# Adaptive layer norm feed-forward on eight cores: loads on two queues, 128-column variance matmuls, one square root

## The chip, the cores and the metric

The kernel runs on all 8 cores of one Trainium2 chip. Each core takes two of the sixteen batches; the cores share nothing and don't talk to each other. The time is that of the slowest core, in microseconds on the device. TensorE (PE) does the matmuls, VectorE (DVE), ScalarE (ACT) and GpSimd (POOL) the rest, and SyncE (SP) issues DMAs; ACT can issue DMAs too.

## The reference

A modulated and demodulated projection of x, and then three layers of a network whose weights are booleans read as +1 and -1. The result is added to x.

```python
ys = y * scale                                   # y: cond (16, 256), scale = 1/16
d = rsqrt(einsum('bi,io->bo', ys * ys, weight * weight) + 1e-8)
h = einsum('bsi,io->bso', x * ys[:, None, :], weight) * d[:, None, :]
h = concatenate([h, -h], axis=-1)                # (16, 256, 512)
h = relu(s0 * (h @ pm1(k0))) * 2                 # k0 (512, 1024)
h = relu(s1 * (h @ pm1(k1))) * 2                 # k1 (1024, 1024)
out = x + s2 * (h @ pm1(k2))                     # k2 (1024, 256)
```

x is (16, 256, 256), weight (256, 256), all float32.

## The kernel before, in words

Everything is held with features on the 128 partitions, so that a core's 2 x 256 rows are 512 columns (ROWS). A feature dimension of 256 is two tiles (KD), one of 1024 eight (KH). The order on each engine is written out by hand, with semaphores between the engines; no scheduler moves anything.

**Loads (L138 to L149).** SP issues all of them on one queue: `small` in two parts (the first holds the upper half of `weight`, cond and the scales; the second the lower half of `weight`), interleaved with the two feature tiles of x's batch 0 (L141), then x's batch 1 (L142), k0 in two parts (L145), k1 in four (L148) and k2 (L149).

**Wake (L293 to L297).** PE runs 22 matmuls of constants, waits for the first part of `small`, and runs 3 more.

**Variance (L304 to L311).** For each feature tile kt, two matmuls (one for each output tile m) of w2, the squares of the weights that ACT makes at L190, with ys2, which has two columns, one for each batch. They sum into two different banks, two columns each. `variance(0)` comes ahead of the projections, `variance(1)` between the first tile's and the second's.

**Projection (L299 to L302).** The fp32 matmul of modulated weights (w_mod, L220) with x, 256 columns, for batch b, output tile m and input tile kt. Batch 0 goes tile by tile as x arrives (L315 to L323), then batch 1 (L326 to L329). An fp32 matmul shows as two instructions in the profile: 8 projections are 16 rows, 4 variance matmuls 8.

**Demodulation.** ACT takes two square roots (L196), one for each m, and DVE turns them into 1/sqrt with one Newton step (L234 to L245). ACT then scales each projection out of its bank into h0's high part (L203), DVE writes the rest as the low part (L257).

**Layers.** Each layer's input is such a pair of high and low parts (fp32r), so each weight is used twice. k0 is folded on DVE (L251): tiles 0 and 1 before the low parts of the projection, tiles 2 to 7 after them. Layer 1 does its output tiles 0 and 1 by batch and part (L340, 16 matmuls of 256 columns), the rest and layers 2 and 3 at L352, 200 matmuls in all. POOL turns k1 and k2 into weights (L176, L180). Each layer's results leave PSUM through ACT and DVE; the last goes through DVE to the output (L288, L154).

Of the kernel before, what the change touches and what calls it, by code (L numbers as in the profile page):

```python
# [16 lines left out]
P = 128  # L17
BATCH, SEQ, D = 16, 256, 256
HID = 1024
EPS = 1e-8  # L20
MOD_SCALE = D ** -0.5
B = BATCH // CORES
ROWS = B * SEQ
KD, KH = D // P, HID // P
BANKS = 8
WAKE = 22, 3
SPLIT_M = 2
K0_LOADS, K1_LOADS = 2, 4

# [1 line left out]
FIRST = SCALES + 3  # L31
# [7 lines left out]
def build(nc, x, small, k0, k1, k2, out):  # L39
# [5 lines left out]
    with ctx:  # L45
# [3 lines left out]
        def sem(name):  # L49
            return ctx.enter_context(nc.semaphore(name))  # L50
# [49 lines left out]

        def var_bank(m):

            return bank[KD * m][:, 0:B]

        def of_tile(t, m):
            return t[:, m * B:(m + 1) * B]

        def cols(b):
            return slice(b * SEQ, (b + 1) * SEQ)
# [2 lines left out]
            return t.rearrange("p (b s) -> p b s", b=B)  # L112

        w_in, k2_in = [sem(f"w_in{kt}") for kt in range(KD)], sem("k2_in")
        x0_in, x1_in = [sem(f"x0_in{kt}") for kt in range(KD)], sem("x1_in")
        k0_in = [sem(f"k0_in{i}") for i in range(K0_LOADS)]
        k1_in = [sem(f"k1_in{i}") for i in range(K1_LOADS)]

# [16 lines left out]
        @block.sync  # L135
        def _(sp):

            for kt in range(KD):  # L138
                a, z = (FIRST, SMALL) if kt else (0, FIRST)
                sp.dma_start(small_sb[:, a:z], small[:, a:z]).then_inc(w_in[kt], 16)  # L140
                sp.dma_start(x_sb[:, 0, kt], x[:, 0, kt]).then_inc(x0_in[kt], 16)  # L141
            sp.dma_start(x_sb[:, 1], x[:, 1]).then_inc(x1_in, 16)  # L142
            n = KH // K0_LOADS
            for i in range(K0_LOADS):
                sp.dma_start(k0_sb[:, i * n:(i + 1) * n], k0[:, i * n:(i + 1) * n]).then_inc(k0_in[i], 16)  # L145
            n = KH // K1_LOADS
            for i in range(K1_LOADS):
                sp.dma_start(k1_sb[:, i * n:(i + 1) * n], k1[:, i * n:(i + 1) * n]).then_inc(k1_in[i], 16)  # L148
            sp.dma_start(k2_sb[:], k2).then_inc(k2_in, 16)  # L149


            for i, (m, a, z) in enumerate(PIECES):
                sp.wait_ge(y_made, i + 1)
                sp.dma_start(out[:, m, a:z], y_sb[:, m, a:z]).then_inc(y_stored, 16)  # L154
            sp.wait_ge(y_stored, 16 * len(PIECES))
# [26 lines left out]
        @block.scalar  # L182
        def _(act):

            act.activation(root[:, 0:1], idle[:, 0:1], ACT.Sqrt).then_inc(root_table, 1)


            for kt in range(KD):
                act.wait_ge(w_in[kt], 16)
                act.activation(w2[:, kt], w(kt), ACT.Square).then_inc(w2_made, 1)  # L190

            act.wait_ge(eps_made, 1)
            act.wait_ge(root_table, 1)
            for m in range(KD):
                act.wait_ge(var_summed, m + 1)
                act.activation(of_tile(root, m), var_bank(m), ACT.Sqrt, bias=eps[:]).then_inc(root_made, 1)  # L196


            act.wait_ge(demod_made, 1)
            for b in range(B):  # L200
                for m in range(KD):
                    act.wait_ge(proj_done, KD * b + m + 1)
                    act.activation(h0[0][:, m, cols(b)], proj_bank(b, m), ACT.Copy,  # L203
                                   scale=demod[:, m * B + b:m * B + b + 1]).then_inc(h0_high, 1)


            for m in range(KH):
                act.wait_ge(h1_summed, m + 1)
                act.activation(h1[0][:, m], bank[m][:], ACT.Relu).then_inc(h1_high, 1)  # L209
            for m in range(KH):  # L210
                act.wait_ge(h2_summed, m + 1)
                act.activation(h2[0][:, m], bank[m][:], ACT.Relu).then_inc(h2_high, 1)  # L212

        @block.vector
        def _(dve):
# [7 lines left out]
            dve.scalar_tensor_tensor(ys2[:], small_sb[:, COND:SCALES], MOD_SCALE ** 2, small_sb[:, COND:SCALES],  # L223
                                     ALU.mult, ALU.mult).then_inc(ys2_made, 1)
            modulate(0, 0)
            modulate(1, 0)
            dve.wait_ge(w_in[1], 16)
            modulate(0, 1)
            modulate(1, 1)

            dve.wait_ge(root_made, KD)
            dve.reciprocal(rough[:], root[:]).then_inc(demod_steps, 1)  # L234
            for m in range(KD):
                dve.tensor_scalar(of_tile(var, m), var_bank(m), EPS, None, ALU.add).then_inc(var_made, 1)
            dve.wait_ge(demod_steps, 1)
            dve.wait_ge(var_made, KD)
            dve.wait_ge(gain_steps, 4)
            dve.scalar_tensor_tensor(step_a[:], rough[:], -0.5, var[:], ALU.mult, ALU.mult).then_inc(demod_steps, 1)  # L240
            dve.tensor_scalar(rough_gain[:], rough[:], gain[:], None, ALU.mult).then_inc(demod_steps, 1)
# [49 lines left out]
        def _(pe):  # L291
# [12 lines left out]
            def variance(kt):  # L304

                pe.wait_ge(w2_made, kt + 1)
                for m in range(KD):
                    mm = pe.matmul(var_bank(m), w2[:, kt, m * P:(m + 1) * P], ys2[:, kt * B:(kt + 1) * B],  # L308
                                   start=(kt == 0), stop=(kt == KD - 1))
                    if kt == KD - 1:  # L310
                        mm.then_inc(var_summed, 1)  # L311

            pe.wait_ge(ys2_made, 1)
            variance(0)
            for kt in range(KD):  # L315
                pe.wait_ge(x0_in[kt], 16)
                pe.wait_ge(w_mod_made[0], kt + 1)
                for m in range(KD):
                    mm = project(0, m, kt)
# [1 line left out]
                        mm.then_inc(proj_done, 1)  # L321
                if kt + 1 < KD:
                    variance(kt + 1)  # L323
            pe.wait_ge(x1_in, 16)
            pe.wait_ge(w_mod_made[1], KD)
            for m in range(KD):  # L326
                for kt in range(KD):
# [82 lines left out]
```

## Time and profile before

| | us |
|---|---|
| median of 3 runs | 61.8 (61.55 to 61.81) |
| span of the profiled execution, slowest core | 59.3 |
| span of its quickest core | 56.1 |
| PE busy | 55.5 (94% of the span) |
| L352 on the chain that ended last | 42.2 |
| L301 (projection) busy on PE | 6.9 |

The profiled execution has no time of its own beside its span; the spans run from a core's first to its last instruction, and the device time of the runs is 2.5 us longer than the longest of them. Times in the rows are us from the start of the core's span unless they are marked ns. PE's busy share is high throughout because each matmul's record overlaps the next, so it doesn't tell at which rate PE works. PEclk is the clock that the throttle granted, as a share.

### The profile page before, as it was taken

How to read it: one execution, taken by the hardware profiler on the slowest of the kernel's cores; microseconds unless marked ns; L12 is line 12 of the kernel's file. 1: busy time of each engine (PE TensorE's matmuls, PEld its weight loads, DVE VectorE, ACT ScalarE, POOL GpSimd, SP SyncE). 2: the span in 40 equal slices, each digit the busy share in tenths (PEclk: the TensorE clock that was granted, in tenths of full speed). 3: DMA queues.
4: the chain of work that ended last, by engine and by line, in shares of the span. 5: the costliest groups of instructions: out<-in, count | busy, mean ns of one | idle time of the engine just before them, and what ended most of it. 6: DMA issues, size and time to landing. Idle time of an engine off the chain costs nothing.

```text
span 59.3 us, 672 instructions; the slowest of 8 cores (56.1 to 59.3 us)
## 1 busy us (share of the span) xinstructions
PE 55.5 (94%) x265; PEld 46.7 (79%) x265; DVE 20.2 (34%) x43; ACT 14.2 (24%) x26; POOL 14.3 (24%) x20
## 2 busy tenths in 40 slices
PE   4999999999999999999999999999999999999910
PEld 5968788897788888888888888888888888899900
DVE  0042259169999950401304022040310404042130
ACT  5422225334665700404012040210403004000000
POOL 1053000999999995000000000000000000000000
PEclk9999999999999999999999999999999999999999
DMA  0697999880000000000000000000000000003302
GB/s 0 171 64 140 272 329 221 249 311 15 0 0 11 0 0 0 0 0 0 0 0 0 0 0 0 0 0 0 0 0 11 0 0 0 0 0 130 126 10 88
DMA packets 2162, 3.18 MB, mean 54 GB/s; under 512 B 240, under 2 KB 1008, under 8 KB 2160
## 3 DMA queue, kind: packets, MB, share of 16 engines
q1 hardware_dynamic: 2160, 3.15, 20.0%
q8 instruction: 2, 0.03, 0.2%
HBM read 2.63 MB, written 0.52 MB: 53 GB/s over the span
## 4 chain that ended last, share of the span: by engine, by line
PE 79%; DMA 9%; DVE 3%; SPq 2%; ACT 1%; issue 1%
PE bank L352 71%; DMA x_sb<-in_x_dram 9%; PE bank L301 8%; DVE wt L251 2%; SPq L140 1%; ACT h_hi L203 1%; DVE y_sb L288 1%; DVE h_lo L257 1%; SPq L141 1%
## 5 line engine op out<-in xcount | busy, mean ns | idle before, releaser
L352 PE MATMUL bank<-h_hi,wt 128*128 128x512 f32 (+1 forms) x100 | 23.8, 373 | 0.1
L352 PE MATMUL bank<-h_lo,wt 128*128 128x512 f32 (+1 forms) x100 | 23.7, 372 | 0.0
L352 PEld LDWEIGHTS bank<-h_hi,wt 128*128 128x128 f32 x100 | 17.8, 188 | 3.6 <-DVE wt L251 0.3
L352 PEld LDWEIGHTS bank<-h_lo,wt 128*128 128x128 f32 x100 | 17.8, 188 | 3.3
L276 DVE SCALAR_TENSOR_TENSOR h_lo<-bank,h_hi 128x512 fp32r<-128x512 f32 x8 | 5.5, 692 | 23.3 <-ACT h_hi L212 23.3
L176 POOL TENSOR_SCALAR wt<-k_sb,twice_sign,minus_sign 128x1024 fp32r<-128x1024 uint8 x8 | 10.8, 1363 | 5.5 <-DMA k_sb<-in_k_dram 5.5
L212 ACT ACTIVATE h_hi<-bank 128x512 fp32r<-128x512 f32 x8 | 4.8, 599 | 24.2 <-PE bank L352 24.2
L301 PE MATMUL bank<-x_sb,w_mod 128*128 128x256 f32 x16 | 6.9, 607 | 0.1
L301 PEld LDWEIGHTS bank<-x_sb,w_mod 128*128 128x128 f32 x16 | 4.8, 317 | 1.2 <-DMA x_sb<-in_x_dram 0.2
L209 ACT ACTIVATE h_hi<-bank 128x512 fp32r<-128x512 f32 x8 | 4.7, 598 | 3.2 <-PE bank L352 1.9
L272 DVE SCALAR_TENSOR_TENSOR h_lo<-bank,h_hi 128x512 fp32r<-128x512 f32 x8 | 4.9, 678 | 0.0
L251 DVE TENSOR_TENSOR wt<-k_sb 128x256 fp32r<-128x256 uint8 x8 | 4.3, 600 | 0.3 <-DMA k_sb<-in_k_dram 0.3
L288 DVE SCALAR_TENSOR_TENSOR y_sb<-bank,small_sb,x_sb 128x256 f32<-128x256 f32 (+1 forms) x3 | 1.7, 573 | 4.9 <-PE bank L352 4.9
L294 PE MATMUL bank<-const-bfloat16-1.0 128*128 128x128 bf16 x22 | 2.5, 309 | 0.8 <-PEq L402 0.8
L294 PEld LDWEIGHTS bank<-const-bfloat16-1.0 128*128 128x128 bf16 x22 | 2.3, 143 | 0.7 <-issue 0.7
L203 ACT ACTIVATE h_hi<-bank,demod 128x256 fp32r<-128x256 f32 x4 | 1.9, 475 | 3.2 <-PE bank L301 3.2
L257 DVE SCALAR_TENSOR_TENSOR h_lo<-bank,demod,h_hi 128x256 fp32r<-128x256 f32 x4 | 1.9, 482 | 1.8 <-ACT h_hi L203 1.8
L308 PEld LDWEIGHTS bank<-ys,w 128*128 128x128 f32 x8 | 2.0, 327 | 0.5 <-issue 0.3
L180 POOL TENSOR_SCALAR wt<-k_sb 128x2048 fp32r<-128x2048 uint8 x1 | 1.9, 1893 | 0.0
L308 PE MATMUL bank<-ys,w 128*128 128x2 f32 x8 | 1.8, 334 | 0.0
L220 DVE TENSOR_SCALAR w_mod<-small_sb 128x256 f32<-128x256 f32 x4 | 1.2, 350 | 1.7 <-DMA small_sb<-in_small_dram 1.7
L190 ACT ACTIVATE w<-small_sb 128x256 f32<-128x256 f32 x2 | 0.8, 417 | 3.0 <-DMA small_sb<-in_small_dram 3.0
(27 smaller groups left out, 10.9 us busy)
## 6 DMA issues: line engine op xcount, KB each, us to landing
k_sb<-in_k_dram SPq DMA_DIRECT2D x7, 256.0 KB, 7.6
x_sb<-in_x_dram SPq DMA_DIRECT2D x2, 128.0 KB, 4.0
x_sb<-in_x_dram SPq DMA_DIRECT2D x1, 256.0 KB, 5.5
out_dram<-y_sb SPq DMA_DIRECT2D x1, 256.0 KB, 2.0
out_dram<-y_sb SPq DMA_DIRECT2D x2, 128.0 KB, 2.0
small_sb<-in_small_dram SPq DMA_DIRECT2D x1, 131.5 KB, 2.5
small_sb<-in_small_dram SPq DMA_DIRECT2D x1, 128.0 KB, 4.0
```

The costliest lines, as they stand in the source:

```text
L176: pool.tensor_scalar(wt1[:, m], k1_sb[:, m], twice_sign1[:], minus_sign1[:], ALU.mult, ALU.add).then_inc(wt1_made, 1)
L203: act.activation(h0[0][:, m, cols(b)], proj_bank(b, m), ACT.Copy, scale=demod[:, m * B + b:m * B + b + 1]).then_inc(h0_high, 1)
L209: act.activation(h1[0][:, m], bank[m][:], ACT.Relu).then_inc(h1_high, 1)
L212: act.activation(h2[0][:, m], bank[m][:], ACT.Relu).then_inc(h2_high, 1)
L251: dve.tensor_tensor(wt0[:, m], k0_sb[:, m, 0], k0_sb[:, m, 1], ALU.subtract).then_inc(wt0_made, 1)
L257: dve.scalar_tensor_tensor(h0[1][:, m, cols(b)], proj_bank(b, m), demod[:, m * B + b:m * B + b + 1], h0[0][:, m, cols(b)].bitcast(fp32), A ...
L272: dve.scalar_tensor_tensor(h1[1][:, m], bank[m][:], 0.0, h1[0][:, m].bitcast(fp32), ALU.max, ALU.subtract).then_inc(h1_split, 1)
L276: dve.scalar_tensor_tensor(h2[1][:, m], bank[m][:], 0.0, h2[0][:, m].bitcast(fp32), ALU.max, ALU.subtract).then_inc(h2_split, 1)
L294: pe.matmul(bank[1][:, 0:P], idle, idle, start=True, stop=True)
L301: return pe.matmul(proj_bank(b, m), w_mod[:, b, kt, m * P:(m + 1) * P], x_sb[:, b, kt], start=(kt == 0), stop=(kt == KD - 1))
L308: mm = pe.matmul(var_bank(m), w2[:, kt, m * P:(m + 1) * P], ys2[:, kt * B:(kt + 1) * B], start=(kt == 0), stop=(kt == KD - 1))
L352: mm = pe.matmul(sums, weights[kt], h[part][:, kt, a:z], start=(part == 0 and kt == 0), stop=(part == 1 and kt == kts - 1))
```

## The change

The loads are issued from two engines. SP issues the first part of `small`, then both tiles of x's batch 0 as one DMA with one semaphore, then k0, k1 and k2. ACT issues the second part of `small` and x's batch 1, ahead of its table load. PE waits for the whole of batch 0 before its first projection.

The variance matmuls have 128 columns: ys2's two columns of a tile, repeated 64 times by a stride of zero. Both output tiles sum into one bank, 128 columns each, of which the first two are read. One semaphore step tells that they are done. One square root on ACT and one addition on DVE then take all four columns, through an access pattern over both groups. The wake has 4 matmuls in its second part instead of 3, and DVE modulates tile 1 of batch 0 before tile 0 of batch 1.

```diff
-WAKE = 22, 3
+WAKE = 22, 4
+WIDE = P
...
         def var_bank(m):
 
-            return bank[KD * m][:, 0:B]
+            return bank[0][:, m * WIDE:(m + 1) * WIDE]
+
+        var_sums = bank[0][:, 0:KD * WIDE].rearrange("p (m w) -> p m w", m=KD)[:, :, 0:B]
...
-            for kt in range(KD):
-                a, z = (FIRST, SMALL) if kt else (0, FIRST)
-                sp.dma_start(small_sb[:, a:z], small[:, a:z]).then_inc(w_in[kt], 16)
-                sp.dma_start(x_sb[:, 0, kt], x[:, 0, kt]).then_inc(x0_in[kt], 16)
-            sp.dma_start(x_sb[:, 1], x[:, 1]).then_inc(x1_in, 16)
+            sp.dma_start(small_sb[:, 0:FIRST], small[:, 0:FIRST]).then_inc(w_in[0], 16)
+            sp.dma_start(x_sb[:, 0], x[:, 0]).then_inc(x_in[0], 16)
...
+            act.dma_start(small_sb[:, FIRST:SMALL], small[:, FIRST:SMALL]).then_inc(w_in[1], 16)
+            act.dma_start(x_sb[:, 1], x[:, 1]).then_inc(x_in[1], 16)
             act.activation(root[:, 0:1], idle[:, 0:1], ACT.Sqrt).then_inc(root_table, 1)
...
-            for m in range(KD):
-                act.wait_ge(var_summed, m + 1)
-                act.activation(of_tile(root, m), var_bank(m), ACT.Sqrt, bias=eps[:]).then_inc(root_made, 1)
+            act.wait_ge(var_summed, 1)
+            act.activation(by_tile(root), var_sums, ACT.Sqrt, bias=eps[:]).then_inc(root_made, 1)
...
             modulate(0, 0)
-            modulate(1, 0)
             dve.wait_ge(w_in[1], 16)
             modulate(0, 1)
+            modulate(1, 0)
             modulate(1, 1)
...
-            for m in range(KD):
-                dve.tensor_scalar(of_tile(var, m), var_bank(m), EPS, None, ALU.add).then_inc(var_made, 1)
+            dve.tensor_scalar(by_tile(var), var_sums, EPS, None, ALU.add).then_inc(var_made, 1)
...
+                ys2_wide = ys2[:, None, kt * B:(kt + 1) * B].broadcast_to([P, WIDE // B, B])
                 for m in range(KD):
-                    mm = pe.matmul(var_bank(m), w2[:, kt, m * P:(m + 1) * P], ys2[:, kt * B:(kt + 1) * B],
-                                   start=(kt == 0), stop=(kt == KD - 1))
-                    if kt == KD - 1:
-                        mm.then_inc(var_summed, 1)
+                    mm = pe.matmul(var_bank(m), w2[:, kt, m * P:(m + 1) * P], ys2_wide,
+                                   start=(kt == 0 and m == 0), stop=(kt == KD - 1), skip_group_check=True)
+                if kt == KD - 1:
+                    mm.then_inc(var_summed, 1)
...
             variance(0)
+            pe.wait_ge(x_in[0], 16)
             for kt in range(KD):
-                pe.wait_ge(x0_in[kt], 16)
                 pe.wait_ge(w_mod_made[0], kt + 1)
```

On SP, at the start of the program, before the change (small_sb holds the weights, and the last figure is the elements of a partition):

```order
1 L140 DMA small_sb<-in_small_dram 128x263
2 L141 DMA x_sb<-in_x_dram 128x256
3 L140 DMA small_sb<-in_small_dram 128x256
4 L141 DMA x_sb<-in_x_dram 128x256
5 L142 DMA x_sb<-in_x_dram 128x512
6 L145 DMA k_sb<-in_k_dram 128x2048 x2
7 L148 DMA k_sb<-in_k_dram 128x2048 x4
8 L149 DMA k_sb<-in_k_dram 128x2048
```

and after it:

```order
1 L141 DMA small_sb<-in_small_dram 128x263
2 L142 DMA x_sb<-in_x_dram 128x512
3 L145 DMA k_sb<-in_k_dram 128x2048 x2
4 L148 DMA k_sb<-in_k_dram 128x2048 x4
5 L149 DMA k_sb<-in_k_dram 128x2048
```

Batch 0 of x is one DMA, k0 comes right behind it, and two DMAs have left the queue. They are at the start of ACT, which before reads

```order
0 L182 UNCONDITIONAL_BRANCH [waits barrier_Pool_Activation_PE_DVE_SP_release]
1 L185 ACT_TABLE_LOAD
2 L185 ACTIVATE root<-const-bfloat16-1.0 128x1
3 L190 ACTIVATE w<-small_sb 128x256 [waits w_in0]
4 L190 ACTIVATE w<-small_sb 128x256 [waits w_in1]
5 L196 ACTIVATE root<-bank,eps 128x2 [waits var_summed,root_table,eps_made]
6 L196 ACTIVATE root<-bank,eps 128x2 [waits var_summed]
```

and after:

```order
0 L182 UNCONDITIONAL_BRANCH [waits barrier_Pool_Activation_PE_DVE_SP_release]
1 L185 DMA small_sb<-in_small_dram 128x256
2 L186 DMA x_sb<-in_x_dram 128x512
3 L187 ACT_TABLE_LOAD
4 L187 ACTIVATE root<-const-bfloat16-1.0 128x1
5 L192 ACTIVATE w<-small_sb 128x256 [waits w_in0]
6 L192 ACTIVATE w<-small_sb 128x256 [waits w_in1]
7 L197 ACTIVATE root<-bank,eps 128x4 [waits var_summed,root_table,eps_made]
```

Both issues stand ahead of the table load and of the squares of the weights (L192), and one square root is left. On PE, from the wake to the projections of batch 0 (w_mod are the modulated weights), before:

```order
2 L297 MATMUL bank<-const-bfloat16-1.0 128x128 [waits w_in0]
3 L297 MATMUL bank<-const-bfloat16-1.0 128x128 x2
4 L308 MATMUL bank<-ys,w 128x2 [waits w2_made,ys2_made]
5 L308 MATMUL bank<-ys,w 128x2
6 L301 MATMUL bank<-x_sb,w_mod 128x256 [waits w_mod_made0,x0_in0]
7 L301 MATMUL bank<-x_sb,w_mod 128x256
8 L308 MATMUL bank<-ys,w 128x2 [waits w2_made]
9 L308 MATMUL bank<-ys,w 128x2
10 L301 MATMUL bank<-x_sb,w_mod 128x256 [waits w_mod_made0,x0_in1]
```

and after:

```order
2 L297 MATMUL bank<-const-bfloat16-1.0 128x128 [waits w_in0]
3 L297 MATMUL bank<-const-bfloat16-1.0 128x128 x3
4 L309 MATMUL bank<-ys,w 128x128 [waits w2_made,ys2_made]
5 L309 MATMUL bank<-ys,w 128x128
6 L301 MATMUL bank<-x_sb,w_mod 128x256 [waits w_mod_made0,x_in0]
7 L301 MATMUL bank<-x_sb,w_mod 128x256
8 L309 MATMUL bank<-ys,w 128x128 [waits w2_made]
9 L309 MATMUL bank<-ys,w 128x128
10 L301 MATMUL bank<-x_sb,w_mod 128x256 [waits w_mod_made0]
```

The order of the matmuls is the same; the variance has 128 columns, and the wait for the second half of x stands ahead of the first projection.

## Rows read from the trace of the kernel before

**Rows 1.** Spans of two cores and their mean granted clock.

```profile
core 0: 56.1 us, clock 1.000
...
core 5: 59.3 us, clock 1.000
```

**Rows 2.** Chain that ended last, core 5: start us, us, what.

```profile
2.09 5.30 DMA x_sb<-in_x_dram
...
12.32 0.48 ACT h_hi L203
...
12.84 0.48 DVE h_lo L257
13.32 0.97 DVE wt L251
...
14.33 42.22 PE bank L352 x200
```

**Rows 3.** The same chain on core 0.

```profile
9.46 1.92 PE bank L340 x16
11.38 41.95 PE bank L352 x200
```

**Rows 4.** PE in order of time, core 5: start us, us, instructions.

```profile
3.27 0.50 PE L297 MATMUL bank<-const-bfloat16-1.0 128*128 128x128 bf16 x3
3.81 0.98 PE L308 MATMUL bank<-ys,w 128*128 128x2 f32 x4
4.66 2.05 PE L301 MATMUL bank<-x_sb,w_mod 128*128 128x256 f32 x4
6.50 0.85 PE L308 MATMUL bank<-ys,w 128*128 128x2 f32 x4
7.44 4.85 PE L301 MATMUL bank<-x_sb,w_mod 128*128 128x256 f32 x12
```

**Rows 5.** The same: core 0 (three rows), core 1, core 3.

```profile
3.48 0.72 PE L308 MATMUL bank<-ys,w 128*128 128x2 f32 x4
4.06 1.11 PE L301 MATMUL bank<-x_sb,w_mod 128*128 128x256 f32 x4
...
6.62 2.84 PE L301 MATMUL bank<-x_sb,w_mod 128*128 128x256 f32 x12
...
6.92 3.67 PE L301 MATMUL bank<-x_sb,w_mod 128*128 128x256 f32 x12
...
7.03 5.29 PE L301 MATMUL bank<-x_sb,w_mod 128*128 128x256 f32 x12
```

**Rows 6.** SP's issues in order of time, core 5.

```profile
2.56 0.43 SPq L142 DMA_DIRECT2D x_sb<-in_x_dram  x1
3.03 0.90 SPq L145 DMA_DIRECT2D k_sb<-in_k_dram  x2
```

**Rows 7.** Issue to landing, core 5: L141 (x2), L142 (x1), L145 (x2).

```profile
DMA to landing us min/median/max: 2.8/4.0/5.3
...
DMA to landing us min/median/max: 5.5/5.5/5.5
...
DMA to landing us min/median/max: 5.9/6.0/6.1
```

**Rows 8.** By stretch, core 5: the last columns are PEclk, DMA share, GB/s.

```profile
4.00:5.00 1.00, 1.00 0.27 49
...
8.00:9.00 1.00, 1.00 0.98 354
```

**Rows 9.** ACT and DVE in order of time, core 5.

```profile
0.72 1.28 ACT L185 ACT_TABLE_LOAD   x1 [0.72 <-PEq L402]
...
8.76 0.47 ACT L203 ACTIVATE h_hi<-bank,demod 128x256 fp32r<-128x256 f32 x1 [1.10 <-PE bank L301]
8.98 0.76 DVE L251 TENSOR_TENSOR wt<-k_sb 128x256 fp32r<-128x256 uint8 x2 [0.34 <-DMA k_sb<-in_k_dram]
...
9.65 0.89 DVE L257 SCALAR_TENSOR_TENSOR h_lo<-bank,demod,h_hi 128x256 fp32r<-128x256 f32 x2
```

More of the change, by code:

```diff
@@ L101, in var_bank, with by_tile @@
         def var_bank(m):
-            return bank[KD * m][:, 0:B]
-        def of_tile(t, m):
-            return t[:, m * B:(m + 1) * B]
+            return bank[0][:, m * WIDE:(m + 1) * WIDE]
+        var_sums = bank[0][:, 0:KD * WIDE].rearrange("p (m w) -> p m w", m=KD)[:, :, 0:B]
+        def by_tile(t):
+            return t.rearrange("p (m b) -> p m b", m=KD)
         def cols(b):
@@ L114, in build @@
         w_in, k2_in = [sem(f"w_in{kt}") for kt in range(KD)], sem("k2_in")
-        x0_in, x1_in = [sem(f"x0_in{kt}") for kt in range(KD)], sem("x1_in")
+        x_in = [sem(f"x_in{b}") for b in range(B)]
         k0_in = [sem(f"k0_in{i}") for i in range(K0_LOADS)]
@@ L225, in _ @@
             modulate(0, 0)
-            modulate(1, 0)
             dve.wait_ge(w_in[1], 16)
             modulate(0, 1)
+            modulate(1, 0)
             modulate(1, 1)
-            dve.wait_ge(root_made, KD)
+            dve.wait_ge(root_made, 1)
             dve.reciprocal(rough[:], root[:]).then_inc(demod_steps, 1)
-            for m in range(KD):
-                dve.tensor_scalar(of_tile(var, m), var_bank(m), EPS, None, ALU.add).then_inc(var_made, 1)
+            dve.tensor_scalar(by_tile(var), var_sums, EPS, None, ALU.add).then_inc(var_made, 1)
             dve.wait_ge(demod_steps, 1)
-            dve.wait_ge(var_made, KD)
+            dve.wait_ge(var_made, 1)
             dve.wait_ge(gain_steps, 4)
@@ L323, in _ @@
                     variance(kt + 1)
-            pe.wait_ge(x1_in, 16)
+            pe.wait_ge(x_in[1], 16)
             pe.wait_ge(w_mod_made[1], KD)
```

## The prediction

> **What bounds the kernel now.** I read the spans of the cores first, then the chain that ended last on two cores, then the order of time on TensorE, and last the DMA issues. The slowest core has a span of 59.3 us and the quickest 56.1 us, running the same program [rows 1]. The reader is to find where those 3.2 us are. The chains answer it [rows 2, 3]: from the first L352 matmul to its last, core 5 takes 42.22 us and core 0 41.95 us, so nearly all of the difference lies ahead of L352, which starts at 14.33 us on core 5 and at 11.38 us on core 0. The span is that start plus 45.0 us. The median of the runs is 61.8 us, 2.5 us over the profiled span; I take those 2.5 us as fixed.
>
> Ahead of L352, the twelve last projection instructions (an fp32 matmul shows as two) take 4.85 us on core 5, 5.29 on core 3, 3.67 on core 1 and 2.84 on core 0 [rows 4, 5]. It is one form, one shape, and none of them waits in between: 0.44 us each on core 3, 0.24 on core 0. These are TensorE's two levels, 1.2 and 2.4 GHz. The granted clock reads 1.00 on cores 0 and 5 alike [rows 1], so here that column doesn't tell the levels apart, and the durations must. Core 0 was at the high level from its first projections at 4.06 us on (1.11 us for four, where core 5 took 2.05), behind wake matmuls and a variance group without a long gap. Core 1 wins 1.6 us against core 3, so its last 1.6 us, from about 9 us, ran high. Core 5 wins 0.44 us. Ahead of the rise the stream is broken by waits and by 2-column variance matmuls: a group of four occupies TensorE for 0.85 to 0.98 us at the low level and streams only two columns each.
>
> The second bound is data. The second half of x's first batch is issued at 2.09 us and lands 5.3 us later, at 7.39 us, and core 5's chain goes through it [rows 2, 7]. The third is the tail: after the last projection at 12.30 us come ScalarE 0.48, VectorE 0.48 and the fold of k0's third tile 0.97, and then L352 [rows 2].
>
> **The change, part by part.** *Loads.* The weights' second half and x[1] move from SP's queue to ACT's; x[1] is issued at about 1.15 instead of 2.56 us, k0 at 1.62 instead of 3.03 [rows 6]. The first batch is one DMA, issued at 1.15 us, where its first half was issued; that half landed 2.8 us later [rows 7], at 3.95 us, with 260 KB moved. If only its own 128 KB come on top, 0.36 us at 354 GB/s [rows 8], x[0] lands at 4.3 us; if the other queue gets an even share, the other 512 KB come with it, 1.45 us, and it is 5.4 us. The upper bound is x[1]'s landing of now, 2.56 + 5.5 = 8.06 us [rows 6, 7], less 1.41 us of earlier issue: 6.7 us. That one has in it the stretch from 4 to 5 us in which only 49 GB/s come [rows 8]. By then some 400 KB of one queue have been moved; I read the hole as tied to the third DMA of a queue, and x[0] and x[1] are each the second of theirs. Nothing in the trace excludes that it is tied to the hour. I take 4.8 us, and keep 4.3 to 6.7 for the range.
>
> The Trainium skill speaks against the second queue: DMA: Bandwidth & Descriptors, section "Issuing engines are not separate DMA queues", says that DMAs of several engines run on the same 16 DMA engines and interleave, and that issuing from two saves issue time only. By that rule x[0] comes with x[1], as in the first rival; no row here shows two queues at once.
>
> *ScalarE.* Two issues of about 0.43 us push the table load from 0.72 to 1.65 us; with its 1.28 us [rows 9] and the first square root it ends near 3.15 us. The weights land at 3.2 us on core 5. Where they come sooner, up to 0.3 us are lost, most of it behind the longer wake.
>
> *TensorE up to the projections.* One more wake matmul is at most 0.17 us (0.50 for three [rows 4]). The variance matmuls get 128 columns instead of 2. From below: a group takes 0.72 us on core 0 and 0.85 to 0.98 on core 5 as now. From above: half of four 256-column projections, 1.03 us low. I take 0.9 low and 0.6 high, within 0.2 us of now. The first group ends at 3.27 + 0.43 + 0.9 = 4.6 us, so TensorE then waits 0.2 us for x[0].
>
> *TensorE from 4.8 us.* The four, the variance group and the twelve are at the high level 1.11 + 0.6 + 2.84 less 0.25 us of overlapping ends, 4.3 us; at the low one 2.05 + 0.9 + 5.29 less 0.4, 7.8 us [rows 4, 5]. What the wide matmuls buy is the level. The nearest rows are core 0 (high by 4.06 us, an unbroken stream; taken as 3.5 us, where its variance group is already short) and core 1 (high at 9 us, a broken one). The new stream has full columns from 3.27 us on and a gap of 0.2 us; I put the rise in the middle, 6.25 us. The 1.45 us before it run low and do 0.73 us of high work, so the projections end at 4.8 + 4.3 + 0.7 = 9.8 us. The sixteen L340 add 1.9 us [rows 3]: 11.7 us.
>
> *Demodulation.* One square root and one addition less are worth nothing: on core 5 ScalarE already has demod and waits for a projection until 8.76 us [rows 9]. That was 1.4 us after the second variance group (6.50 + 0.85). In the new order this group ends near 6.9 us, so demod is there by 8.3, with the projections running to 9.8. Without that cover it would be a few tenths.
>
> *What is late next.* VectorE folds k0's first two tiles before it splits anything, and waits for k0 until 3.03 + 5.9 = 8.95 us [rows 6, 7, 9]. From there 0.76 (two folds), 0.89 (batch 0), 0.97 (batch 1), 0.97 (the third fold) [rows 2, 9] and 0.04 give 12.6 us. k0 is issued 1.4 us sooner but behind the same bytes; I count 0.55 us of it, landing 8.4 us: 12.0 us. This is later than 11.7, so L352 starts at 12.0 us instead of 14.33.
>
> **Sum:** 61.8 - 2.35 = 59.45, taken as 59.4 us. With x[0] at 4.3 us and a rise at 3.5, the PE chain gives 10.5 us; VectorE with k0 at 7.6 us gives 11.2: 58.7. With x[0] at 5.4 and a rise at 8 us: 5.4 + 4.3 + 1.3 + 1.9 = 12.9 us, 60.4. The slowest of eight cores counts, so the late end weighs more.
>
> **Rivals.** *x[0] comes late.* It waits for all 772 KB with the hole in them: 6.7 us. TensorE, which projects the first half from 4.66 us today, stands idle for 2.1 us, and the level doesn't rise early. Low throughout, 6.7 + 7.8 + 1.9 = 16.4 us, 63.9 us in all; if it rises at 11.2 us (core 5's now, within half a microsecond), 1.65 us less: 14.8 us, 62.2. I take 62.6. It is slower from x[0] at 6.3 us on (6.3 + 7.8 - 1.6 + 1.9 = 14.4). For it speaks the hole, and 5.5 us from issue to landing for x[1]; against it, that x[0] stands second in its queue, where a DMA took 2.8 us. Chance 0.20.
>
> *The level stays as it was.* x[0] at 4.8 us, but wider matmuls don't raise the level sooner: 4.8 + 7.8, less 0.7 us after 11.2, plus 1.9: 13.8 us, 61.3 us. For it: core 5 ran full projections without a gap from 7.44 us and won only 0.44 us on core 3. The Trainium skill has the clock follow how busy the array has been (TensorE: Matmul & The Clock Gate, section "Part 1: The HAM clock gate"); core 0's early rise agrees, as far as one core can show it. Chance 0.12.
>
> *k0 is the bound.* If x[1] on the other queue delays it by 0.6 us, to 9.55: 13.2 us, 60.7 us. Chance 0.05.
>
> *The two cancel.* x[0] at 5.8 us and no earlier rise: 5.8 + 7.8 - 1.2 + 1.9 = 14.3 us, no change. Chance 0.08.
>
> **How the numbers follow.** The forecast has 0.55. About 0.5% (0.3 us) is what a measurement of this kernel can tell from no change. Faster by more: 0.55 + 0.12 + 0.05 = 0.72; the same 0.08; slower 0.20. The range goes from 58.4 us, just below the early end, to 62.3 us, which takes in the milder half of the late rival.
>
> **What would show it.** In the changed profile the twelve projections should take under 3.7 us on every core; x[0] should land before 5.4 us; L352 should start near 12 us on the slowest core, and its stretch should still be 42.0 to 42.3 us. If TensorE idles more than 1 us ahead of the first projection, the late-x rival is there. If it doesn't idle and the twelve still take 5 us, the level is what failed. If L352 waits for the third fold and k0 landed last, VectorE's chain is the floor. The prediction is wrong altogether if L352's own stretch changes, which nothing in the change touches.

## The result, and the profile after

| | before | after |
|---|---|---|
| median, us | 61.79 | 62.73 (62.6 to 63.02) |
| ratio | | 1.027, 95% interval 1.021 to 1.033 |
| span of the slowest core, us | 59.3 | 60.8 |
| span of the quickest core, us | 56.1 | 56.8 |

The change makes the kernel 2.7% slower where 59.4 us was forecast. The profiled execution took 62.6 us, 1.8 us more than its longest span, and it is 1.7 to 1.9 us in every run whose time and spans are known. By that the profile of the kernel before, with its span of 59.3 us, is of an execution of about 61.1 us (an estimate), quicker than the median of 61.8, and the 2.5 us stated for it are too much. (Some runs on the chip were disturbed; the ratios below leave them out, the times are medians of all runs, and so a ratio can differ from that of two medians.)

First the spans of the cores, which answer to [rows 1]:

```profile
core 0: 57.0 us, clock 1.000
...
core 3: 60.8 us, clock 1.000
core 4: 60.3 us, clock 0.999
core 5: 56.8 us, clock 1.000
...
core 7: 60.5 us, clock 1.000
```

They spread over 4 us. The chain that ended last on core 3 [rows 2] shows that the stretch of the large matmuls (now L353) is unchanged, 42.23 us, and starts at 15.85 instead of 14.33 us (start us, us, what):

```profile
10.95 0.56 DVE step_a L240
...
11.79 0.90 DVE demod L245
12.69 0.57 DVE wt L251 x2
...
13.31 1.66 DVE h_lo L257 x4
14.97 0.84 DVE wt L251
...
15.85 42.23 PE bank L353 x200
```

The chain goes through the demodulation (step_a to demod) on cores 3 and 7, as it did on no core before. TensorE in order of time, to be laid beside [rows 4, 5], on core 3 and, last two rows, the twelve projections of core 4 and of core 0:

```profile
3.90 0.61 PE L297 MATMUL bank<-const-bfloat16-1.0 128*128 128x128 bf16 x4 [0.63 <-DMA small_sb<-in_small_dram]
4.43 1.19 PE L309 MATMUL bank<-ys,w 128*128 128x128 f32 x4
7.28 2.07 PE L301 MATMUL bank<-x_sb,w_mod 128*128 128x256 f32 x4 [1.65 <-DMA x_sb<-in_x_dram]
9.14 1.06 PE L309 MATMUL bank<-ys,w 128*128 128x128 f32 x4
10.00 3.24 PE L301 MATMUL bank<-x_sb,w_mod 128*128 128x256 f32 x12
...
9.15 4.35 PE L301 MATMUL bank<-x_sb,w_mod 128*128 128x256 f32 x12
...
7.77 2.75 PE L301 MATMUL bank<-x_sb,w_mod 128*128 128x256 f32 x12
```

Two things moved in opposite directions. The twelve projections are shorter: 3.24 us on the slowest core against 4.85, and 2.75 to 4.35 over the cores against 2.84 to 5.29, so more of them run at the high level. But the first projection starts at 7.28 us where it started at 4.66, behind 1.65 us of idle time for x. Over the cores it starts at 5.2 to 7.3 us (4.1 to 5.3 before). The first weights are late too: TensorE's second wake part began at 3.06 us on five cores of the kernel before, and now begins at 3.3 to 4.1 us. The issue to landing of x's first batch (L142) and second batch (L186, on ScalarE's queue), core 3, which answers to [rows 7]:

```profile
DMA to landing us min/median/max: 6.1/6.1/6.1
...
DMA to landing us min/median/max: 6.3/6.3/6.3
```

and busy time by stretch on core 3 and, last row, core 0 (last column GB/s), which answers to [rows 8]:

```profile
3.00:4.00 1.00, 0.37 (x5) 0.11 (x3) 0.12 (x2) 0.26 (x2) 0.07 (x1) 1.00 1.93 204
4.00:5.00 1.00, 1.00 (x7) 0.84 (x7) 1.00 (x5) 0.60 (x2) 0.74 (x3) 1.00 0.13 20
...
4.00:5.00 1.00, 0.71 (x5) 0.52 (x4) 0.62 (x3) 0.12 (x1) 0.84 (x5) 1.00 1.02 238
```

On core 3 the gap in the transfers from 4 to 5 us is still there, and x's first batch, not yet landed, sits in it as a whole; before, its first half was through (3.95 us on core 5) and TensorE had work. But the gap isn't what the slow cores have in common. Only cores 1, 3 and 4 have it. Core 0 moves 238 GB/s in that stretch, and its x still comes only at 6.31 us. What all eight cores share is that the two batches, issued at the same time on two queues, land together: x[0] 4.0 to 6.1 us from its issue, and x[1] 0.2 to 0.3 us behind it.

Last, GpSimd on core 3 in order of time, and below it VectorE's demod on core 5 of the same execution:

```profile
10.31 4.04 POOL L176 TENSOR_SCALAR wt<-k_sb,twice_sign,minus_sign 128x1024 fp32r<-128x1024 uint8 x3 [4.78 <-DMA k_sb<-in_k_dram]
...
8.82 0.16 DVE L245 SCALAR_TENSOR_TENSOR demod<-step_b,rough_gain 128x4 f32<-128x4 f32 x1
```

On core 3's chain two instructions of four columns take 0.56 and 0.90 us; on core 5, where GpSimd begins k1 only at 12.26 us, demod takes 0.16. On core 3 they fall into GpSimd's work on k1, since x was late and k1 was not. So it is on cores 4 and 7 (0.84 and 0.90 us); on the other five, where GpSimd starts later than demod, both take 0.16.

### The profile page after: what moved, and what is told of

It is laid out like the page before. It is cut to its first block, busy times and chain, and to the rows that moved or that the text cites. A ratio compares the mean times of both kernels' runs of the same rounds, so it can differ in the third digit from the quotient of the medians.

```text
span 60.8 us, 670 instructions; the slowest of 8 cores (56.8 to 60.8 us)
## 1 busy us (share of the span) xinstructions
PE 54.9 (90%) x266; PEld 45.9 (75%) x266; DVE 20.8 (34%) x42; ACT 13.5 (22%) x25; POOL 14.8 (24%) x20
## 4 chain that ended last, share of the span: by engine, by line
PE 69%; DVE 9%; issue 0%
PE bank L353 69%; DVE h_lo L257 3%; DVE wt L251 2%; DVE demod L245 1%; DVE step_a L240 1%; DVE y_sb L288 1%; DVE rough_gain L241 0%; DVE step_b L243 0%
## 5 line engine op out<-in xcount | busy, mean ns | idle before, releaser
L353 PE MATMUL bank<-h_hi,wt 128*128 128x512 f32 (+1 forms) x100 | 23.8, 373 | 0.2 <-DVE wt L251 0.2
L353 PE MATMUL bank<-h_lo,wt 128*128 128x512 f32 (+1 forms) x100 | 23.7, 372 | 0.0
L353 PEld LDWEIGHTS bank<-h_hi,wt 128*128 128x128 f32 x100 | 17.8, 188 | 3.7 <-DVE wt L251 0.4
L353 PEld LDWEIGHTS bank<-h_lo,wt 128*128 128x128 f32 x100 | 17.8, 188 | 3.3
L176 POOL TENSOR_SCALAR wt<-k_sb,twice_sign,minus_sign 128x1024 fp32r<-128x1024 uint8 x8 | 11.3, 1424 | 4.8 <-DMA k_sb<-in_k_dram 4.8
L301 PE MATMUL bank<-x_sb,w_mod 128*128 128x256 f32 x16 | 5.3, 488 | 1.6 <-DMA x_sb<-in_x_dram 1.6
L301 PEld LDWEIGHTS bank<-x_sb,w_mod 128*128 128x128 f32 x16 | 3.8, 254 | 2.5 <-DMA x_sb<-in_x_dram 1.9
L309 PE MATMUL bank<-ys,w 128*128 128x128 f32 x8 | 2.3, 436 | 0.0
```

What stands on the lines that cost most here:

```text
L176: pool.tensor_scalar(wt1[:, m], k1_sb[:, m], twice_sign1[:], minus_sign1[:], ALU.mult, ALU.add).then_inc(wt1_made, 1)
L301: return pe.matmul(proj_bank(b, m), w_mod[:, b, kt, m * P:(m + 1) * P], x_sb[:, b, kt], start=(kt == 0), stop=(kt == KD - 1))
L353: mm = pe.matmul(sums, weights[kt], h[part][:, kt, a:z], start=(part == 0 and kt == 0), stop=(part == 1 and kt == kts - 1))
```

## The experiments

Theory: the wide variance brings the high level sooner and gains; the loads lose more than that. Rivals: the width or the single root is the loss; or GpSimd beside VectorE is.

**The compute part alone: wide_one_queue.** The changed kernel with the loads of the kernel before.

```diff
-            sp.dma_start(small_sb[:, 0:FIRST], small[:, 0:FIRST]).then_inc(w_in[0], 16)
-            sp.dma_start(x_sb[:, 0], x[:, 0]).then_inc(x_in[0], 16)
+            for kt in range(KD):
+                a, z = (FIRST, SMALL) if kt else (0, FIRST)
+                sp.dma_start(small_sb[:, a:z], small[:, a:z]).then_inc(w_in[kt], 16)
+                sp.dma_start(x_sb[:, 0, kt], x[:, 0, kt]).then_inc(x0_in[kt], 16)
+            sp.dma_start(x_sb[:, 1], x[:, 1]).then_inc(x1_in, 16)
...
-            act.dma_start(small_sb[:, FIRST:SMALL], small[:, FIRST:SMALL]).then_inc(w_in[1], 16)
-            act.dma_start(x_sb[:, 1], x[:, 1]).then_inc(x_in[1], 16)
```

> Takes back the loads of the change: all on SP's queue, x's first batch in two halves, as in the kernel before; wake, 128-column variance, one square root and one addition stay. Theory 1 (the second queue and the wait for the whole first batch cost the time, the wide variance gains): TensorE doesn't idle ahead of the first projection, the high level comes earlier than before on most cores, 59.8 to 61.2 us. Theory 2 (the loads are neutral, and the wide variance or the single square root costs): 62.3 to 62.9 us, as the changed kernel.

Measured: 60.13 us against 61.8 of the kernel before. The loads of the change cost the difference to 62.73, 2.6 us. One of the seven runs of the kernel before beside it took 59.47 us, the other six 61.74 to 62.40, so this comparison and the next have no interval. In that one run all eight cores had spans of 56.5 to 57.7 us, about as short as those of wide_alone below (55.6 to 57.4), and why is not known.

**The loads alone: two_queues_alone.** The kernel before with the loads (and VectorE's order of w_mod) of the change.

```diff
+            sp.dma_start(small_sb[:, 0:FIRST], small[:, 0:FIRST]).then_inc(w_in[0], 16)
+            sp.dma_start(x_sb[:, 0], x[:, 0]).then_inc(x_in[0], 16)
...
+            act.dma_start(small_sb[:, FIRST:SMALL], small[:, FIRST:SMALL]).then_inc(w_in[1], 16)
+            act.dma_start(x_sb[:, 1], x[:, 1]).then_inc(x_in[1], 16)
             act.activation(root[:, 0:1], idle[:, 0:1], ACT.Sqrt).then_inc(root_table, 1)
```

> The loads of the change alone on the kernel before: two queues, the first batch as one DMA, and VectorE's order of the modulated weights with it; 2-column variance, two square roots, wake of 3. Theory 1: x's first batch lands at 5.2 to 7.3 us as in the changed kernel, the level rises later than there, 63.0 to 63.9 us. Theory 2: 61.6 to 62.0 us, as before.

Measured: 63.26 us against 61.8. The loads alone lose 1.5 us; under the wide variance they lose 2.6. So the two parts don't simply add up: with the loads of the change the compute part gives 0.5 us (63.26 to 62.73), with those of before 1.7. TensorE, core 0, in order of time:

```profile
7.12 2.08 PE L300 MATMUL bank<-x_sb,w_mod 128*128 128x256 f32 x4 [1.60 <-DMA x_sb<-in_x_dram]
```

**The width alone: wide_alone.** The kernel before, and nothing but the columns.

```diff
+        def var_wide(m):
+            return bank[KD * m][:, 0:P]
...
+                ys2_wide = ys2[:, None, kt * B:(kt + 1) * B].broadcast_to([P, P // B, B])
                 for m in range(KD):
-                    mm = pe.matmul(var_bank(m), w2[:, kt, m * P:(m + 1) * P], ys2[:, kt * B:(kt + 1) * B],
+                    mm = pe.matmul(var_wide(m), w2[:, kt, m * P:(m + 1) * P], ys2_wide,
```

> The kernel before with nothing changed but the columns of the variance matmuls, 128 instead of 2 (own banks, two square roots, wake of 3, loads on one queue). Theory (the width alone is what brings the high level earlier and gave the 1.7 us of wide_one_queue): 59.9 to 60.6 us, and the slowest core's twelve projections in under 4 us. Rival (the wake of 4 and the single square root have a share in it): 60.7 to 61.5 us.

Measured: 59.87 us, ratio 0.968 (0.959 to 0.976). Here is its slowest core, 4, from the chain, and then the same stretch of core 1 in order of time:

```profile
3.59 1.18 PE bank L312 x4
4.77 1.71 PE bank L304 x4
6.47 0.58 PE bank L312 x4
...
9.93 2.44 PE bank L344 x16
12.37 42.24 PE bank L356 x200
```

```profile
4.55 1.44 PE L304 MATMUL bank<-x_sb,w_mod 128*128 128x256 f32 x4
5.82 0.61 PE L312 MATMUL bank<-ys,w 128*128 128x128 f32 x4
6.27 2.75 PE L304 MATMUL bank<-x_sb,w_mod 128*128 128x256 f32 x12
```

A variance group costs 1.19 us low instead of 0.98, 0.61 high. On core 1 the level rises within the first four projections, and on all eight cores the twelve take 2.75 to 3.04 us, where before they took 2.84 to 5.29. L356 starts at 12.4 us on the slowest core instead of 14.33. The sixteen L344 take 2.44 instead of 1.9 us on core 4: there VectorE's low parts, behind k0's landing and two folds, are what TensorE waits for, as "what is late next" had it.

**The rest of the compute part: narrow_one_queue.** wide_one_queue at 2 columns: wake of 4, one bank, one square root, one addition.

```diff
-                    mm = pe.matmul(var_bank(m), w2[:, kt, m * P:(m + 1) * P], ys2_wide,
+                    mm = pe.matmul(var_bank(m)[:, 0:B], w2[:, kt, m * P:(m + 1) * P], ys2[:, kt * B:(kt + 1) * B],
```

> wide_one_queue with the variance matmuls back at 2 columns: what is left of the change is the wake of 4, one bank, one square root and one addition. Theory (only the width counts): 61.6 to 62.0 us, as before. Rival (the square root counts): 60.5 to 61.4 us.

Measured: 61.82 us, ratio 1.001 (0.993 to 1.010). The single root and the longer wake are worth nothing that can be measured, at 2 columns; at 128, wide_one_queue and wide_alone don't differ either.

**The dose: wide_32.** wide_alone with 32 columns.

```diff
-            return bank[KD * m][:, 0:P]
+            return bank[KD * m][:, 0:32]
...
-                ys2_wide = ys2[:, None, kt * B:(kt + 1) * B].broadcast_to([P, P // B, B])
+                ys2_wide = ys2[:, None, kt * B:(kt + 1) * B].broadcast_to([P, 32 // B, B])
```

> wide_alone with variance matmuls of 32 columns instead of 128. If what raises the level is how many columns TensorE streams: between the two, 60.5 to 61.7 us. If any width beyond the smallest does: 59.6 to 60.2 us, as wide_alone.

Measured: 61.49 us, inside the first line's range, but the kernel before took 61.71 beside it and the ratio is 1.000 (0.995 to 1.005): 32 columns bring nothing that can be measured. The slowest core of its profiled execution (62.24 us) in order of time:

```profile
3.78 1.03 PE L312 MATMUL bank<-ys,w 128*128 128x32 f32 x4
4.62 2.05 PE L304 MATMUL bank<-x_sb,w_mod 128*128 128x256 f32 x4
7.06 1.06 PE L312 MATMUL bank<-ys,w 128*128 128x32 f32 x4 [0.39 <-ACT w L193]
7.94 5.30 PE L304 MATMUL bank<-x_sb,w_mod 128*128 128x256 f32 x12
```

The group occupies TensorE for 1.03 us, nearly as long as at 128 columns, and still the projections of this core stay at the low level to the end. Over the cores the twelve take 2.84 to 5.47 us, spread as in the kernel before.

**Other work in their place: narrow_fillers.** The kernel before, with two matmuls of constants of 128 columns behind each variance matmul.

```diff
+                    for i in range(2):
+                        pe.matmul(bank[1][:, 0:P], idle, idle, start=True, stop=True)
```

> The kernel before with its 2-column variance matmuls, and two matmuls of constants of 128 columns behind each of them, eight more in all. Theory (the level follows TensorE's streaming, whatever is streamed): the level rises early on most cores, 60.0 to 61.0 us, up to 0.9 us of it given back for the fillers' own time. Rival (it is the fp32 matmul's own width that helps, by its result or its weight loads): 61.9 to 62.6 us, before plus the fillers.

Measured: 61.62 us, ratio 0.993 (0.987 to 1.000): a small gain at best, between the two ranges expected. Core 3, the slowest, whose first weights were late as well:

```profile
5.71 2.02 PE L301 MATMUL bank<-x_sb,w_mod 128*128 128x256 f32 x4
...
8.53 4.25 PE L301 MATMUL bank<-x_sb,w_mod 128*128 128x256 f32 x12
```

With its fillers a variance group delays the first projection by 0.3 us more (1.15 us from the group's start instead of 0.85), and the rise comes only partly forward: the twelve take 3.20 to 4.69 us over the cores, where wide_alone had 2.75 to 3.04. So the fillers are no replacement. Which property of the wide variance matmuls brings the rise forward stays open; that widening them does is shown.

**GpSimd beside VectorE: after_pool_waits.** The changed kernel; GpSimd starts k1's weights when demod is made.

```diff
             pool.wait_ge(sign_made, 2)
+            pool.wait_ge(demod_made, 1)
```

> The changed kernel with one wait more: GpSimd starts k1's weights only when demod is there. Theory 1b (GpSimd's long instructions beside VectorE's small ones made step_a and demod 0.6 to 0.9 us long instead of 0.16 on the slow cores): step_a and demod are 0.16 us on every core, the cores with this chain on their end gain about 0.6 us, then the projections at the low level bound them: 61.9 to 62.4 us. Rival (the chain of demodulation is not what sets the end, late x alone does): 62.6 to 62.8 us.

Measured: 63.05 us (62.49 to 63.64), no gain, and above both ranges. Core 3, VectorE in order of time, and core 7's chain:

```profile
10.75 0.16 DVE L241 SCALAR_TENSOR_TENSOR step_a<-rough,var 128x4 f32<-128x4 f32 x1
...
11.15 0.16 DVE L246 SCALAR_TENSOR_TENSOR demod<-step_b,rough_gain 128x4 f32<-128x4 f32 x1
```

```profile
1.15 5.78 DMA x_sb<-in_x_dram
...
6.97 2.07 PE bank L302 x4
9.04 0.85 PE bank L310 x4
9.90 4.23 PE bank L302 x12
14.13 1.90 PE bank L342 x16
16.03 41.95 PE bank L354 x200
```

The mechanism is as thought: without GpSimd the same instructions take 0.16 us, on all eight cores. But it was not the bound. The end is set by late x and projections at the low level, 16.03 us here, and the demodulation had only come up beside it.

**Which part of the loads: four kernels more.** All have the compute part of the change; they differ in how x's first batch is issued and waited for, and in what ScalarE's queue carries. x1_on_sp moves x's second batch behind the first; weights_on_act does so too, and has the first batch in halves with a wait for each:

```diff
-            act.dma_start(x_sb[:, 1], x[:, 1]).then_inc(x_in[1], 16)
+            sp.dma_start(x_sb[:, 1], x[:, 1]).then_inc(x_in[1], 16)
```

> The changed kernel with x's second batch back on SP's queue, behind the first; ScalarE issues only the second half of the weights. Theory 1 with an even share of the DMA engines (x's first batch is late because the second batch comes beside it): the first batch lands 0.7 us or more earlier, 61.4 to 62.2 us. Rival (it is late because of the gap in the transfers at 4 to 5 us, whatever stands beside it): landing 5 to 7 us as in the changed kernel, 62.4 to 63.0 us.

> The changed kernel with x on SP's queue, the first batch in two halves with a wait for each, and only the weights' second half on ScalarE's queue. If the second queue costs by delaying what SP's queue carries: the first weights land 0.3 us or more later and the first half of x too, 60.8 to 61.8 us. If the whole batch's wait was the cost: 59.5 to 60.3 us, as wide_one_queue or better, since the weights' second half comes 1.5 us sooner.

halves_two_queues (above the dots, with a wait for each half) and whole_one_queue (below them, with nothing left on ScalarE's queue):

```diff
-            sp.dma_start(x_sb[:, 0], x[:, 0]).then_inc(x_in[0], 16)
+            for kt in range(KD):
+                sp.dma_start(x_sb[:, 0, kt], x[:, 0, kt]).then_inc(x0_in[kt], 16)
...
             sp.dma_start(x_sb[:, 0], x[:, 0]).then_inc(x_in[0], 16)
+            sp.dma_start(small_sb[:, FIRST:SMALL], small[:, FIRST:SMALL]).then_inc(w_in[1], 16)
+            sp.dma_start(x_sb[:, 1], x[:, 1]).then_inc(x_in[1], 16)
```

> The changed kernel with x's first batch in two DMAs and a wait for each, both on SP, while ScalarE still issues the weights' second half and x's second batch. Theory Q (the second queue's data take a share of the DMA engines, and the first half is late too): first half lands at 4 us or later, about 62.0 to 62.7 us. Rival W (the wait for the whole batch alone costs, the queues don't): first half lands at 3.5 to 4 us, 59.8 to 60.6 us, as wide_one_queue.

> The changed kernel with all loads on SP's queue: first part of the weights, the whole first batch, the weights' second part, the second batch. If waiting for the whole batch is what costs: 61.2 to 62.3 us, as the kernels with two queues. If the second queue is what costs: the first batch lands by 5 us, 59.8 to 60.6 us.

Measured, as ratios to the kernel before (with intervals where there are such; the others are of medians):

| | ScalarE's queue carries nothing | the weights' second half | that and x[1] |
|---|---|---|---|
| x[0] in halves | 0.973 (60.13 us) | 0.977 (0.966 to 0.989) | 1.009 (1.001 to 1.017) |
| x[0] whole | 0.997 (0.991 to 1.003) | 1.005 (62.1 us) | 1.027 (1.021 to 1.033) |

The first four projections in order of time, with the idle time ahead of them: weights_on_act core 5 (its latest start), whole_one_queue cores 1 and 2, and halves_two_queues core 1:

```profile
6.00 2.08 PE L302 MATMUL bank<-x_sb,w_mod 128*128 128x256 f32 x4 [0.51 <-DMA x_sb<-in_x_dram]
```

```profile
7.06 2.08 PE L301 MATMUL bank<-x_sb,w_mod 128*128 128x256 f32 x4 [1.71 <-DMA x_sb<-in_x_dram]
...
4.77 1.03 PE L301 MATMUL bank<-x_sb,w_mod 128*128 128x256 f32 x4
```

```profile
7.24 2.07 PE L302 MATMUL bank<-x_sb,w_mod 128*128 128x256 f32 x4 [1.72 <-DMA x_sb<-in_x_dram]
```

Waiting for the whole first batch costs 2 to 3% in each column (whole_one_queue also has the weights' second half later, so its figure is an upper one). x[1] on ScalarE's queue costs 3.2% with halves and about 2.2% with the whole batch. The weights' second half there costs under 1%, which these runs can't tell from nothing; its 60.45 us lies between the two ranges expected. So neither "only the wait" (rival W) nor "only the queue" is true. Even on one queue a core may get its whole batch late: core 1 waited 1.71 us, core 2 not at all.

The landings of the profiled executions, one for each kernel, bear this out in part. x's first half lands 3.6 us after its issue in weights_on_act and 4.6 us in halves_two_queues, as means over the eight cores: x[1] beside it costs a microsecond. For the whole batch the means are 4.5 us in whole_one_queue, 5.2 in x1_on_sp and 5.2 in the changed kernel. There x[1] on the other queue makes no difference to the landing, against what was expected of x1_on_sp, though its median is 0.6 us lower. Where those 0.6 us come from is not shown.

**What is queued behind: k_held.** The changed kernel; SP issues k0, k1 and k2 when all of x has landed.

```diff
+            sp.wait_ge(x_in[0], 16)
+            sp.wait_ge(x_in[1], 16)
             n = KH // K0_LOADS
```

> The changed kernel with SP issuing k0, k1 and k2 only after all of x has landed. Theory H1 (the gap in the transfers at 4 to 5 us comes from the many DMAs queued behind x): x lands by 5 us on all cores and TensorE's projections start there, though k0 then lands after 8.5 us. Theory H2 (the gap has nothing to do with what is queued behind): x still lands at 5.2 to 7.3 us on most cores, k0 near 10 us and more, 63.5 to 66 us.

Measured: 61.98 us, ratio 1.004 (0.994 to 1.014). Neither line of the expectation fits. x's first batch takes 4.1 to 5.8 us from its issue to land, 5.0 in the mean, hardly better than the 4.0 to 6.1 us and 5.2 of the changed kernel, so what is queued behind x isn't what makes it late, which speaks against H1. But the kernel isn't slowed, it is some 2% quicker than the changed one, though k0 is issued at 7.20 us on core 0 instead of 1.62:

```profile
7.20 0.80 SPq L147 DMA_DIRECT2D k_sb<-in_k_dram  x2
```

On that core the last part of x comes slowly though only x itself is still on its way (last column GB/s), so a share of the bandwidth alone doesn't explain a late x:

```profile
5.00:6.00 1.00, 1.00 0.28 100
6.00:7.00 1.00, 1.00 0.08 31
```

Why it gains stays open. GpSimd starts later here too, but after_pool_waits shows that this alone brings nothing.

**The level or the idle time: after_filled.** The changed kernel with sixteen matmuls of constants ahead of the wait for x.

```diff
+            for i in range(16):
+                pe.matmul(bank[1][:, 0:P], idle, idle, start=True, stop=True)
             pe.wait_ge(x_in[0], 16)
```

> The changed kernel with sixteen more matmuls of constants of 128 columns between the first variance group and the wait for x, 0.9 to 1.7 us of streaming where TensorE stood idle for 0.5 to 1.7 us. If what the wait costs is above all the level: the projections run high from their start on most cores, 61.0 to 62.0 us. If it is the idle time itself: 62.5 to 63.2 us.

Measured: ratio 1.019 (1.003 to 1.035) from two runs, 62.62 and 63.43 us, which doesn't tell it from the changed kernel. In its profile three cores have all sixteen projections at the high level, against two, as core 2 here, but on core 4 x came at 8.2 us:

```profile
7.38 1.13 PE L301 MATMUL bank<-x_sb,w_mod 128*128 128x256 f32 x4 [0.47 <-DMA x_sb<-in_x_dram]
...
8.29 2.08 PE L301 MATMUL bank<-x_sb,w_mod 128*128 128x256 f32 x4 [1.03 <-DMA x_sb<-in_x_dram]
```

Inconclusive: fillers can raise the level, and the slowest of eight cores is still the one whose x comes last.

**Versions that beat both: wide_alone_pool and wide_one_queue_pool.** wide_alone, and wide_one_queue, with GpSimd waiting for k0's third tile.

```diff
             pool.wait_ge(sign_made, 2)
+            pool.wait_ge(wt0_made, SPLIT_M + 1)
```

> wide_alone, and GpSimd starts k1's weights only when VectorE has made the third tile of k0. Theory (GpSimd's long instructions beside VectorE lengthen the third fold, which L352 of the kernel before waits for on the slowest core): the third fold takes 0.42 us instead of 0.8 to 1.3, 59.4 to 59.8 us, 0.1 to 0.4 us under wide_alone. Rival (the slowest core is set by the projections, or k1's weights get late): 59.8 to 60.3 us.

> The same wait of GpSimd in wide_one_queue, so with one square root, one bank and a wake of 4. If the single square root is worth its 0.2 to 0.3 us once the projections are short: 59.2 to 59.6 us and below wide_alone_pool. If it is hidden, as wide_one_queue against wide_alone says: within 0.3 us of wide_alone_pool.

Measured: 59.50 us, ratio 0.966 (0.959 to 0.973), and 59.51 us, ratio 0.970 (0.963 to 0.977). They can't be told from each other nor from wide_alone (0.959 to 0.976). The eight folds of k0 on core 0 of wide_alone and on core 3, the slowest, of wide_alone_pool (ns, min/median/max):

```profile
L254 DVE TENSOR_TENSOR wt<-k_sb x8: 411/416/1251, 9.2 to 14.2; 128x256 fp32r<-128x256 uint8 x8
```

```profile
L255 DVE TENSOR_TENSOR wt<-k_sb x8: 415/420/426, 10.1 to 14.0; 128x256 fp32r<-128x256 uint8 x8
```

Beside GpSimd most folds keep their 0.42 us; single ones get long (1.25 us on cores 0, 2, 4 and 6 of wide_alone). With the wait that still happens on cores 2 and 7, at about 1.26 us, behind the fold that TensorE waits for.

## Why the prediction was wrong

**Where the time lies: right.** All of it stands ahead of the large matmuls, whose stretch stayed at 41.95 to 42.24 us in every profile quoted here.

**x's first batch at 4.8 us: wrong, and this is the step that failed.** The prediction let x[0] land little later than its own bytes would, on two grounds: that the gap from 4 to 5 us belongs to the third DMA of a queue, and x[0] stands second. In the changed profile it lands at 5.2 to 7.2 us, 6.4 in the mean. On cores 1, 3 and 4 the gap falls on it although it is second in its queue; on the five others there is no gap, and it still lands at 5.2 to 6.6 us. What the runs showed in its place: x[0] lands with x[1], within 0.3 us, and one wait for both halves makes TensorE need the later one. The even share, 5.4 us, and x[1]'s landing of before, 6.7 us, were both in the prediction; seven cores lie above the first, and cores 1 and 3 above the second too. Why x comes later than an even share is open.

**The fixed 2.5 us: wrong.** Time less longest span is 1.8 us in the runs, so the profile that was read is of an execution some 0.7 us quicker than the median. A start of L352 at 12.0 us makes 12.0 + 45.0 + 1.8 = 58.8 us and not 59.4.

**The first rival** had the right mechanism, and it got 0.20. Its 62.6 us for a measured 62.73 is in part luck. Its time stands for a start of L352 at about 15.1 us, which was 15.85, and the 0.7 us of the fixed part made up for it. Of its parts: 2.1 us of idle time were forecast, 0.5 to 1.7 us were found on seven cores and none on core 5; and its "low throughout" held on no core, since the level rose before the last projection on each. No part had the first weights later, 2.9 us from issue to landing in the mean against 2.4. That rival named the wait for all of the batch and the sharing of the DMA engines together; the table shows that each is worth 2 to 3%.

**The rule on two queues.** The Trainium skill (DMA: Bandwidth & Descriptors, "Issuing engines are not separate DMA queues") says that the DMAs interleave and only issue time is saved. The trace agrees, with x[1] 0.2 to 0.3 us behind x[0] on every core, and the table adds a price: 3.2% for x[1] moved beside x's first half, which then lands a microsecond later. The weights' second half, moved alone, came sooner (3.5 to 4.4 us where it was 4.1 to 5.9) and did no harm that these runs can tell.

**The level of TensorE's clock: right with the loads of before.** The prediction put 1.9 us on it, the 59.4 us of the forecast against the 61.3 of "the level stays as it was". With the loads of before, the width alone gave 1.9 us (61.8 to 59.87), and L356 started at 12.4 us on the slowest core, where 12.0 was forecast for the whole change. In the changed kernel it gave less: on core 4 the twelve take 4.35 us, over the 3.7 us set as the sign. The rival "the level stays as it was" is out for 128 columns, and is what happens at 32. The group's cost was mis-sized a little: 1.19 us low, against 0.9 taken and 1.03 as the upper bound.

**Square root and wake: right,** worth nothing (1.001, 0.993 to 1.010).

**What is late next: right in place.** k0's landing and VectorE's chain of folds are what the wide kernel's L344 waits for (2.44 us). What was missed is that a late variance moves the demodulation under GpSimd's work. It made two instructions 0.4 and 0.74 us longer; it was not what set the time.

## What to carry to other kernels

Ask of each load which one the first consumer needs, and keep that one small and alone: here the second queue made nothing needed first come sooner, it let the later load land together with it, and one wait for a whole batch gave up the half that would have kept TensorE at work. Where TensorE does narrow matmuls ahead of its main work, try them at full width: here it cost 0.2 us a group and was worth 3% with the loads of before. When a change has two parts, run each alone: here +1.5 us and -1.9 us hid in one number, and together they made +0.9. Before you add a profile's span to a median, see whether the profiled execution was a typical one.

## What the runs showed of the hardware

The granted clock read 1.00 on cores whose projections ran at half rate; only the durations of one form (0.24 or 0.44 us each) showed the level.

A variance group of 32 columns occupies TensorE nearly as long as one of 128 (1.03 and 1.19 us at the low level), but only the wider one brought the rise forward: 1.000 against 0.968.

Two VectorE instructions on four columns took 0.56 to 0.84 and 0.90 us while GpSimd worked on 1024 columns (cores 3, 4 and 7), and 0.16 us without it. The two between them on core 3 (rough_gain, step_b) were not held up.

In the kernel before, the transfers of each of the eight cores fall to 25 GB/s or less for half a microsecond somewhere from 3 to 5.5 us. In the changed kernel they do so, to 33 or less, on three cores, and on the five others they stay at 129 or more. What it hangs on was not found. Holding back the loads behind x did not bring x sooner.
